# The degree count of the first edge list, woven into the ranking and the placement of the second

**Trace summary.** One profiled execution on the slowest core, in us unless ns is written; L12 is line 12 of the kernel. 1 busy time (PEld: TensorE's weight loads), 2 busy tenths in 40 slices (PEclk: granted clock), 3 DMA queues, 4 the chain that ended last, 5 costly groups with the idle time before them and its releaser, 6 DMA issues. The chain is left out here.

```text
span 3187.4 us, 49964 instructions
## 1 busy us (share of the span) xinstructions
PE 2016.4 (63%) x15604; PEld 1742.5 (55%) x15612; DVE 1730.5 (54%) x4691; ACT 815.7 (26%) x1596; POOL 1752.0 (55%) x1862
## 2 busy tenths in 40 slices
PE   2174000449985998588785899980369995087940
PEld 1163000338874887466674788870358885076930
DVE  6368493457665877588985155554245663000135
ACT  0031000158663000011111266660341112033420
POOL 0376776547775777466551767676367750600046
PEclk9586555779997999789996799995689995599975
DMA  0123000257767555464443211011156560344222
GB/s 9 49 78 37 7 1 18 75 168 222 203 192 183 168 162 157 111 190 140 124 128 97 56 10 11 10 11 10 53 172 178 174 158 1 116 140 138 91 79 80
DMA packets 297144, 319.19 MB, mean 100 GB/s; under 512 B 90644, under 2 KB 260168, under 8 KB 296930
## 3 DMA queue, kind: packets, MB, share of 16 engines
q1 hardware_dynamic: 217106, 174.03, 18.3%
q0 software_dynamic: 71040, 134.50, 16.5%
q10 hardware_dynamic: 8784, 8.00, 0.8%
HBM read 245.78 MB, written 70.56 MB: 99 GB/s over the span
## 5 line engine op out<-in xcount | busy, mean ns | idle before, releaser
L1572 PE MATMUL mix_got<-mix_parts,mix_onehot 128*128 128x256 bf16 x5625 | 677.4, 281 | 117.9 <-issue 31.0
L1369 POOL DMA_INDIRECT mix_rows<-table,residue x549 | 546.8, 996 | 253.1 <-DVE acc L1636 132.2
L1572 PEld LDWEIGHTS mix_got<-mix_parts,mix_onehot 128*128 128x128 bf16 x5625 | 563.0, 101 | 218.6 <-issue 75.0
L2208 POOL DMA_INDIRECT att_rows<-gat_table,att_slots x304 | 286.9, 944 | 119.3 <-issue 87.1
L192 POOL DMA_INDIRECT slot_table_f<-src_f,slot_i_f x256 | 276.9, 1082 | 115.3 <-issue 77.1
L1620 DVE TENSOR_TENSOR acc<-mix_got,acc 128x1024 f32<-128x1024 f32 (+1 forms) x210 | 232.6, 1108 | 82.5 <-PE mix_got L1572 68.0
L1636 DVE TENSOR_TENSOR acc<-acc,mix_rows 128x256 f32<-128x256 f32 x549 | 229.0, 422 | 77.2 <-DMA mix_rows<-table,residue 48.0
L1369 POOL DMA_INDIRECT sage_rows<-table,residue x183 | 185.8, 1015 | 71.5 <-issue 38.8
L1564 PE MATMUL sage_got<-sage_parts,sage_onehot 128*128 128x256 bf16 x1875 | 219.0, 276 | 3.1 <-DVE sage_parts L1602 2.6
L1564 PEld LDWEIGHTS sage_got<-sage_parts,sage_onehot 128*128 128x128 bf16 x1875 | 185.6, 99 | 31.9 <-DVE sage_parts L1602 2.9
L2860 DVE TENSOR_TENSOR e_y<-e_down,e_b 128x256 f32<-128x256 f32 x59 | 25.0, 424 | 322.6 <-PE e_down L2816 322.6
(11 more groups left out here) (539 smaller groups left out, 3622.5 us busy)
## 6 DMA issues: line engine op xcount, KB each, us to landing
mix_onehot<-kept SPq DMA_DIRECT2D x350, 128.0 KB, 2.7
kept<-mix_onehot SPq DMA_DIRECT2D x175, 128.0 KB, 3.7
sage_onehot<-kept SPq DMA_DIRECT2D x175, 128.0 KB, 2.7
e_w<-in_L_ffn_w_dram SPq DMA_DIRECT2D x32, 512.0 KB, 4.5
mix_source<-chosen SPq DMA_DIRECT2D x90, 128.0 KB, 4.2
sorted_x<-zeros SPq DMA_DIRECT2D x8, 1152.0 KB
mix_rows<-table,residue POOLq DMA_INDIRECT x549, 3.3
e_rows<-sorted_x ACTq DMA_DIRECT2D x61, 128.0 KB
```

What stands on the lines that cost most here:

```text
L1369: pool.indirect_dma_start(rows[:, i % RING, :], None, table[:, :], bass.IndirectOffsetOnAxis(ap=slots[:, at:at + 1], axis=0)).then_inc(s_r ...
L1572: last = nc.tensor.matmul(got[:, b, j, :], onehot[:, u % UNITS, j * P:(j + 1) * P], parts[:, part, t, :], start=(m == 0 and part == 0), st ...
L2208: pool.indirect_dma_start(rows[:, r, :], None, gat_table[:, :], bass.IndirectOffsetOnAxis(ap=slots[:, quarter, s:s + 1], axis=0)).then_inc ...
```

**Old kernel.**

| what | value |
|---|---|
| profiled execution, its own time | 3189.12 us |
| its span in the trace | 3187.4 us |
| mean granted TensorE clock | 0.813 |
| busy over the span: PE, DVE, ACT, POOL | 63%, 54%, 26%, 55% |
| list B's ranking: first DVE operation, last one | 73.66 us, 144.72 us |
| list B's placement: first DVE operation, last one | 147.76 us, 270.02 us |
| list A's degree count: first tile compared, last one begun | 271.33 us, 340.25 us |
| last DVE operation of the degree count | 343.24 us |
| last scatter of the degree count (POOL) | 346.82 us |
| first DVE operation of the split | 353.26 us |
| median scatter in the degree count; in list B's ranking | 1426 ns; 966 ns (mean) |
| row gathers of mix3: first, last | 1348.6 us, 1677.5 us |
| POOL busy in 1440 to 1520 us (mix3); in 1120 to 1200 us (mix2) | 50.12 of 80 us; 62.12 of 80 us |

**Computes.**

```python
# list A: 50,000 edges (src, dst) over 3125 nodes, sorted by dst; max pooling in three layers, then a sum
# list B: 32,768 edges over 2048 nodes, for the attention (GAT) that scores the experts
def _pool_max(h, edge_src, edge_dst):
    pooled = jax.ops.segment_max(h[edge_src], edge_dst, num_segments=N)
    cnt = jax.ops.segment_sum(jnp.ones((edge_dst.shape[0],), h.dtype), edge_dst, num_segments=N)
    return jnp.where((cnt > 0)[:, None], pooled, jnp.zeros((), h.dtype))
...
x = _layernorm(y3 + x, ln3_g, ln3_b)                 # third layer: the GNN's output
...
e = jax.nn.leaky_relu(a_src[src] + a_dst[dst], negative_slope=0.2)
denom = jax.ops.segment_sum(ee, dst, num_segments=M)  # over list B
agg = jax.ops.segment_sum(msg, dst, num_segments=M)
```

**Change tried.**

`count_degrees` goes. Its work becomes a class `Degrees`, whose parts are called from three blocks of list B. Its memsets and loads run in `count_streams`. 20 of the 40 pairs of one-hot tiles (`COUNTED`) and the test for sortedness are made in `rank_nodes`, between the rank and the read-back of the ranked nodes. The other 20 are spread over the steps of `place_edges`, each at the end of DVE's step, with TensorE's 10 matmuls for a pair at the end of a later PE step; the results are taken at the end of the placement. The loop over pairs is unrolled, and the total of the order test is added in the same PSUM tile. The 45 scatters of the block that goes are done elsewhere: 6 more in the placement, 4 more in the split, 35 in mix3.

```diff
-SPREAD = {"place": 78, "count": 45, "split": 60, "rank": 33, "layer": 20}
+SPREAD = {"place": 84, "split": 64, "rank": 33, "layer": 20, "last": 35}
+COUNTED = 20
...
-            count_streams(nc, const, B)
-            rank_nodes(nc, const, B)
-            place_edges(nc, const, B, sorted_x, cleared)
-        count_degrees(nc, const, A, B)
+            counting = Degrees(nc, inner, const, A)
+            count_streams(nc, const, B, counting)
+            rank_nodes(nc, const, B, None, counting)
+            place_edges(nc, const, B, sorted_x, cleared, counting)
         split_lists(nc, const, A, B)
...
+class Degrees:
...
+    def build(self, dve, i):
+        L, rows, n, ramp = self.L, self.L.rows, self.L.HALF, self.const["ramp16"]
+        at = slice(i * n, (i + 1) * n)
+        if i >= 2:
+            dve.wait_ge(self.s_used, i - 1)
+        dve.tensor_tensor(self.oh_lo[0:rows, i % 2, :, :],
+                          L.lo_col[0:rows, at].rearrange("p (t o) -> p t o", o=1).to_broadcast([rows, n, P]),
+                          ramp[0:rows, :].rearrange("p (o n) -> p o n", o=1).to_broadcast([rows, n, P]),
+                          ALU.is_equal).then_inc(self.s_oh, 1)
+        dve.tensor_tensor(self.oh_hi[0:rows, i % 2, :, :],
...
+    def compare(self, dve):
+        rows, chain = self.L.rows, Chain(dve, self.s_ch)
+        chain.link(dve.tensor_tensor(self.out_of_order[0:rows, :], self.here[0:rows, :], self.next_[0:rows, :], ALU.is_gt))
+        chain.link(dve.tensor_reduce(self.wrong[0:rows, :], self.out_of_order[0:rows, :], AX_X, ALU.add))
+        dve.sem_inc(self.s_wrong, 1)
...
+    def count(self, pe, i):
...
+        pe.wait_ge(self.s_oh, 2 * i + 2)
+        for j in range(self.L.HALF):
+            last = self.nc.tensor.matmul(self.counts[:, 0:NT], self.oh_lo[0:rows, i % 2, j, :], self.oh_hi[0:rows, i % 2, j, :],
+                                         start=False, stop=False, skip_group_check=True)
+        last.then_inc(self.s_used, 1)
...
+    def take(self, dve):
+        dve.wait_ge(self.s_done, 1)
+        dve.tensor_copy(self.L.degree[:, :], self.counts[:, 0:NT]).then_inc(self.s_done, 1)
+        dve.tensor_copy(self.L.unsorted[:, :], self.counts[:, NT:NT + 1]).then_inc(self.s_done, 1)
+        dve.wait_ge(self.s_done, 3)
...
# count_streams
+        @block.sync
+        def _(sp):
+            counting.load(sp)
+
+        @block.gpsimd
+        def _(pool):
+            counting.clear(pool)
...
# place_edges
+        def due(j):
+
+            return COUNTED + (counting.halves - COUNTED) * max(0, j) // (STEPS - 2) if j < STEPS - 2 else counting.halves
...
                 last.then_inc(s_got, 1)
+                for i in range(due(j - 1), due(j)):
+                    counting.count(pe, i)
+            for i in range(due(STEPS - 1), counting.halves):
+                counting.count(pe, i)
+            counting.close(pe)
...
                 if j > 0:
                     pick(j - 1)
+                for i in range(due(j), due(j + 1)):
+                    counting.build(dve, i)
             pick(STEPS - 1)
+            counting.take(dve)
...
# rank_nodes, TensorE and VectorE
+            if counting is not None:
+                for i in range(COUNTED):
+                    counting.count(pe, i)
...
                 chain.link(dve.tensor_copy(L.tile_f[:, :], L.tile_i[:, :]))
+                if counting is not None:
+                    for i in range(COUNTED):
+                        counting.build(dve, i)
+                    counting.compare(dve)
                 dve.wait_ge(L.s_rd, 16)
...
-        layer("mix3", 2, "enter", tables[2], ping, g_wm3, g_bm3, g_ln3_g, g_ln3_b, pong, ALU.max, no_source, has_edges)
+        layer("mix3", 2, "enter", tables[2], ping, g_wm3, g_bm3, g_ln3_g, g_ln3_b, pong, ALU.max, no_source, has_edges,
+              None, None, SPREAD["last"])
```

More of the change, by code:

```diff
@@ L282, in _ @@
                                                 in1=dst_col[0:rows, :], op0=ALU.mult, op1=ALU.add))
[L285 to L384, removed]
@@ L387, in count_streams, with __init__, clear, load @@
-def count_streams(nc, const, L):
+class Degrees:
+    def __init__(self, nc, ctx, const, L):
+        k = Kit(nc, ctx, L.name + "h")
+        self.nc, self.const, self.L = nc, const, L
+        self.halves = 2 * L.NCH
+        self.oh_lo = k.sb("oh_lo", [P, 2, L.HALF, P], BF16)
+        self.oh_hi = k.sb("oh_hi", [P, 2, L.HALF, NT], BF16)
+        self.per, self.part = L.edges // L.rows, L.edges // STEP // 100
+        self.here = k.sb("here", [P, self.per], I32)
+        self.next_ = k.sb("next_", [P, self.per], I32)
+        self.out_of_order = k.sb("out_of_order", [P, self.per])
+        self.wrong = k.sb("wrong", [P, 1])
+        self.wide = k.sb("wide", [P, self.part * STEP + SPAN], I32)
+        self.counts = k.ps("counts", [P, 512])
+        self.s_oh, self.s_used, self.s_done, self.s_list, self.s_seg, self.s_ch, self.s_big, self.s_wrong, self.s_tail = (
+            k.sem(n) for n in ("oh", "used", "done", "list", "seg", "ch", "big", "wrong", "tail"))
+    def clear(self, pool):
+        pool.memset(self.next_[:, :], 1 << 20).then_inc(self.s_big, 1)
+        pool.memset(self.wide[:, :], 0).then_inc(self.s_big, 1)
+        pool.memset(self.wrong[:, :], 0.0).then_inc(self.s_big, 1)
+    def load(self, sp):
+        L, per, part, here, next_, wide = self.L, self.per, self.part, self.here, self.next_, self.wide
+        dst, src, rows, edges, segments = L.dst, L.src, L.rows, L.edges, L.segments
+        whole, width = (rows - 1) * per, part * STEP
+        sp.dma_start(here[0:rows, :], dst.rearrange("(p n) -> p n", p=rows)).then_inc(self.s_list, 16)
+        sp.wait_ge(self.s_big, 3)
+        sp.dma_start(wide[0:100, 0:width], src.rearrange("(p n) -> p n", n=width)).then_inc(self.s_tail, 16)
+        sp.dma_start(wide[0:99, width:width + SPAN],
+                     src[width:edges].rearrange("(p n) -> p n", n=width)[:, 0:SPAN]).then_inc(self.s_tail, 16)
+        sp.dma_start(next_[0:rows - 1, :], dst[1:1 + whole].rearrange("(p n) -> p n", n=per)).then_inc(self.s_list, 16)
+        sp.dma_start(next_[rows - 1:rows, 0:per - 1], dst[1 + whole:edges].rearrange("(o n) -> o n", o=1)
+                     ).then_inc(self.s_list, 16)
+        sp.wait_ge(self.s_tail, 32)
+        begin = wide[0:100, 0:1]
+        sp.dma_start(segments.rearrange("(p r) n -> p r n", p=100),
+                     bass.AP(begin.tensor, begin.offset, [begin.ap[0], [STEP, part], [1, SPAN + STEP]])
+                     ).then_inc(self.s_seg, 16)
+        sp.wait_ge(self.s_list, 48)
+        sp.wait_ge(self.s_seg, 16)
+    def build(self, dve, i):
[8 more added lines that the diff above has]
+        dve.tensor_tensor(self.oh_hi[0:rows, i % 2, :, :],
+                          L.hi_col[0:rows, at].rearrange("p (t o) -> p t o", o=1).to_broadcast([rows, n, NT]),
+                          ramp[0:rows, 0:NT].rearrange("p (o n) -> p o n", o=1).to_broadcast([rows, n, NT]),
+                          ALU.is_equal).then_inc(self.s_oh, 1)
+    def compare(self, dve):
[3 more added lines that the diff above has]
+        dve.sem_inc(self.s_wrong, 1)
+    def zero(self, start, stop):
+        zero16 = self.const["zero16"]
+        return self.nc.tensor.matmul(self.counts[:, 0:NT + 1], zero16[:, 0:P], zero16[:, 0:NT + 1], start=start, stop=stop,
+                                     skip_group_check=True)
+    def count(self, pe, i):
+        rows = self.L.rows
+        if i == 0:
+            self.zero(True, False)
+        pe.wait_ge(self.s_oh, 2 * i + 2)
[3 more added lines that the diff above has]
+        last.then_inc(self.s_used, 1)
+    def close(self, pe):
+        pe.wait_ge(self.s_wrong, 1)
+        self.nc.tensor.matmul(self.counts[:, NT:NT + 1], self.const["ones"][:, :], self.wrong[:, :], start=False, stop=False,
+                              skip_group_check=True)
+        self.zero(False, True).then_inc(self.s_done, 1)
+    def take(self, dve):
[3 more added lines that the diff above has]
+        dve.wait_ge(self.s_done, 3)
@@ L389, in count_streams @@
+def count_streams(nc, const, L, counting):
     T, degree, ramp, zero16 = L.T, L.degree, const["ramp16"], const["zero16"]
@@ L431, in _, with place_edges @@
                              start=False, stop=True, skip_group_check=True).then_inc(s_done, 1)
-def place_edges(nc, const, L, sorted_x, cleared):
+def place_edges(nc, const, L, sorted_x, cleared, counting):
     T, base, slot_i = L.T, L.base, L.slot_i
@@ L734, in _, with rank_nodes @@
             chain.wait()
-def rank_nodes(nc, const, L, other=None):
+def rank_nodes(nc, const, L, other=None, counting=None):
     lists = [L]
```

**Forecast.** It took the kernel there as a row of successive blocks, so a removed block saves its length less costs elsewhere: -76 + 10 + 16 + 4 = -46 us of 3190.7, predicting 3145 us, 8 times in 10 between 3128 and 3163.

**Effect.** Change in run time: -1.8%.

The kernel after takes 3133.03 us (median of 4 runs, 3129.05 to 3137.27), the kernel before 3190.22 us in the same comparison: a ratio of 0.9822, with a 95% interval of 0.9806 to 0.9837. That is 57.2 us less, inside the predicted range and 11 us beyond the forecast gain of 46 us. The profiled execution took 3131.33 us, its span is 3129.6 us, 57.8 us shorter than before.

A forecast was written before the change was run, and what follows sets the result against it.

The forecast's parts named there:

- the places where the work comes back: List B's ranking, 10 us from a later read-back; the placement, 15 to 17 us; mix3, about 4 us for bursts.
- strongest counter-case: Mix3 pays 44 us for its scatters, no pair hides in the placement (35 us), the ranking loses 12 us: 3206 us.
- The 6 and 4 other scatters fit: Scatters moved outside mix3, 6 to the placement and 4 to the split: they fit, with no cost in the sum.

**Why the prediction was right, and where it missed.**

**The main cause.** The kernel became 57.2 us faster (ratio 0.9822) because the degree count of list A lost its own block: from the placement's last VectorE operation to the split's first one 83.2 us passed before and 2.7 us after. Its 40 pairs of compares cost 9.7 us in list B's ranking and 12.7 us in its placement, since they mostly lie where VectorE had stood idle. -80.5 + 9.7 + 12.7 = -58.1 us, by which the split starts earlier; the profiled span shrank by 57.8 us. That these two agree so closely is partly chance, since 2.5 us of the gain were lost by the embedding and 2.2 us came back behind it. The prediction named this mechanism and the places where the work comes back; its sum was -46 us.

**The block's end was mis-sized.** The prediction left 7 us for taking the counts and the barrier, by the distance from GpSimd's last scatter to the split. It measured 2.7 us. In that old distance lay a delay that belongs to the scatters. With only the 45 scatters moved out of the block and the count left in it, the wait between the block's last VectorE operation and the split's first was 2.09 us instead of 9.86. That gave the kernel nothing that can be measured (ratio 0.9997, 0.9983 to 1.0011), so the moved scatters are not the gain.

**The ranking was right.** The prediction said that twenty pairs and the order test fit in 40 us of idle time but delay the read-back of the ranked nodes by 10 us, as a scatter beside such compares takes 1.43 us instead of 0.97. It came 9.7 us later: 19 of the 25 scatters took 1.43 us, which makes 9.0 us, and 0.7 us were there at the first scatter. That one came at 87.6 and 88.6 us in the two kernels without the new loads in the first count and at 88.1 to 89.4 us in six kernels with them, so the loads cost next to nothing, as the prediction said. With no pairs in the ranking it came at 128.94 us, as before the change (128.88), and with forty at 159.57 us, with VectorE the last to arrive. The cause is the compares' two operands in SBUF: with one of them, the ramp of column numbers, read from PSUM, and compares just as long, the 25 scatters took 958 ns again, the read-back came at 128.33 us instead of 138.60, and the kernel took 3122.13 us, a ratio of 0.9786 against 0.9822. The copy in PSUM is f32 and the ramp in SBUF bf16, but the type is not the cause: a compare in the split with both operands f32 and in SBUF stretched the scatter beside it to 1.59 us. The Trainium skill, page "SBUF — State Buffer", section "SBUF: two separate sides", says that a VectorE instruction with two SBUF inputs and a GpSimd operation that reads SBUF exclude each other on a port pair they share. These runs agree: POOL's scatters started every 1.73 us, the pace of a pair of compares, and every 1.26 us with one operand in PSUM.

**The placement was a little too dear.** The prediction took a pair for 0.65 us beyond a gap of 1.1 us, and added TensorE's matmuls: 15 to 17 us. It was 12.7 us, 0.63 us a pair. A step with a pair takes 4.08 us and one without about 3.8 us, against 3.54 us before; the matmuls overlap VectorE's pair and cost only in the steps without one. Such a step took 3.79 us even at a granted clock of 1.00, so this is not the clock. That a second pair in a step finds no gap was shown by putting all forty there: 41.9 us in place of 12.7, and 3151.77 us in all (ratio 0.989). All forty in the ranking gave 3142.09 us (0.9864). Half and half is better than either end.

**The layer mix3 paid nothing.** The prediction set 4 us for bursts of the 35 scatters that moved there, and its strongest counter-case made them cost 44 us. GpSimd's wait for free ring buffers fell from 76.8 to 20.1 us, and mix3 was no longer than before (302.8 and 302.1 us between the first and the last of its 25 rank gathers). The counter-case is real, but one step further on: with 70 scatters the same stretch took 342.1 us, VectorE waited 43.3 us for rows, and the kernel took 3169.64 us (0.9941).

**"The 6 and 4 other scatters fit" was wrong for the four in the split.** They made GpSimd the last at the barrier, and VectorE waited there for 7.02 us instead of 2.47. With 60 scatters in the split again and 39 in mix3 the wait was 2.46 us, and the embedding, which follows list A's tables, was reached 4.0 us earlier. In the trace before the change GpSimd's last scatter ended 8.4 us ahead of VectorE's last operation there, which looks like room for four more of 1.26 us; but with 64 scatters the barrier opened 8.0 us after the last of them had ended.

**What the miss of 11 us is made of.** What the block's removal gives was put 4.5 us too low, the cost of the placement 3.3 us too high and that of mix3 4 us too high; the four scatters in the split, put at nothing, took back some 2.5 us net. The large terms stand as predicted, and three of the small ones missed in the same direction. What is left, about 2 us, is less than unchanged layers differ by between profiled runs.

**What to carry to other kernels.**

Work that has a block of its own only because it is a separate step is best put where its engine already waits, and in more than one such place: a gap takes work cheaply up to its width and charges in full beyond it. Here the first pair in a step of the placement cost 0.5 us of its 1.73 us, and a second one all 1.73 us (5.81 against 4.08 us a step). Before that, look at what else runs in the gap: here the engine that filled it slowed the one it was waiting for, and moving one operand of a compare to PSUM took that cost away. Do not take the end of the last queued indirect DMA in the trace for the moment at which its engine reaches a barrier: here the barrier opened 8.0 us later.

**What the runs showed of the hardware that was not expected.**

- A `tensor_tensor` of 125x1280 with one operand in PSUM took 1.48 us, as with both in SBUF, but left GpSimd's indirect DMAs at 958 instead of 1425 ns. The operand in PSUM was f32 and the one it replaced bf16.
- In all six kernels with 64 scatters in the split the barrier behind them opened 8.0 us after the last of them had ended in the trace, while VectorE had been done for 4.2 to 5.5 us. Behind the old degree count, whose scatters had come every 1.73 us up to the last few, it was 4.4 us. Neither is explained here.
- TensorE's granted clock in the placement was lower in the mean after the change (0.74 after, 0.88 before, between its levels of 1.2 and 2.4 GHz), and the placement became only 12.7 us longer, as VectorE sets the pace of the steps with a pair.
